# Unread TensorE products with all rows and columns between the first maxima and in the first attention step

## What was changed

The unread products between the first maxima now multiply fp32 tiles with all 128 rows, 128 by 128, instead of bf16 tiles of 48 rows with 512 columns; there are three behind each tile instead of two. In the first step, two such products stand at each of the four places (units 0, 2, 5 and 6) where later steps have products of the step before; they write to the bank of the products with V, before it is first used.

```diff
+            def keep_busy(count, bank):
+                for i in range(count):
+                    pe.matmul(bank[:, 0:P], id_f[:, :], xn[:, 0, :], start=True, stop=True)
...
-                    if not first:
-                        for g, part in BEFORE_AT.get(u, ()):
+                    for g, part in BEFORE_AT.get(u, ()):
+                        if first:
+                            keep_busy(2, bank_o)
+                        else:
                             products(n - 1, (n - 1) % NBUF, (n - 1) % NBUF, g, part)
...
-            def keep_busy(count, rows):
-                for i in range(count):
-                    pe.matmul(bank_s[0], rows[0:ROWS, 0, 0:P], rows[0:ROWS, 0, :], start=True, stop=True)
...
                 elif r > 8:
-                    keep_busy(2, Qs[0])
+                    keep_busy(3, bank_s[0])
             pe.wait_ge(staged[1], 64)
             for r in range(SKEW):
                 max_tile(1, 1, r)
-                keep_busy(2, Qs[0])
+                keep_busy(3, bank_s[0])
```

## What the kernel has to compute

```python
h = _layernorm(x) * (1 + ca) + sa
q, k = apply_rope(h @ Wq.T + bq), apply_rope(h @ Wk.T + bk)    # 16 heads of 8
v = h @ Wv.T + bv
scores = jnp.einsum('bthd,bshd->bhts', q, k) / np.sqrt(8)
attn = jax.nn.softmax(scores, axis=-1)
x = x + ga * (jnp.einsum('bhts,bshd->bthd', attn, v).reshape(B, T, C) @ Wo.T + bo)
h = _layernorm(x) * (1 + cb) + sb
# each expert e of 16, weighted by its share in the top 4 of the router:
acc = acc + (gelu(h @ w1[e] + b1[e]) @ w2[e] + b2[e]) * ce[:, None]
x = x + gb * acc
```

## The kernel as it stood

| | us | share of the span |
|---|---|---|
| median of 3 runs (579.48 to 581.29) | 580.18 | |
| profiled execution, its own time | 580.22 | |
| profiled execution, span | 578.4 | 100% |
| TensorE busy | 542.9 | 94% |
| VectorE busy | 525.7 | 91% |
| ScalarE busy | 472.5 | 82% |
| GpSimd busy | 155.0 | 27% |

### Its profile

How to read it: one execution, slowest core, us unless ns; L and a number is a source line. 1 busy time by engine, 2 the same in 40 slices (tenths; PEclk the granted TensorE clock), 3 DMA queues, 4 the chain that set the end, 5 groups by cost and what they waited for, 6 DMA issues and landing times.

```text
span 578.4 us, 11528 instructions
## 1 busy us (share of the span) xinstructions
PE 542.9 (94%) x4071; PEld 261.4 (45%) x4071; DVE 525.7 (91%) x752; ACT 472.5 (82%) x829; POOL 155.0 (27%) x206
## 2 busy tenths in 40 slices
PE   4868999999999999999999999879899999999996
PEld 3333222222222222222222234358576888888884
DVE  7989899999999999999999977678876999999996
ACT  2540489999999999999999986848766999999995
POOL 3586104422457144423442342000000000000000
PEclk9978599999999999999999999999889999999999
DMA  6169421444235413443244170032146454454322
GB/s 208 48 187 318 82 81 40 104 112 103 54 70 112 112 58 57 111 112 83 46 99 112 58 239 1 6 118 91 27 106 219 138 155 145 137 154 148 102 80 73
DMA packets 52961, 62.25 MB, mean 108 GB/s; under 512 B 7276, under 2 KB 34684, under 8 KB 52904
## 3 DMA queue, kind: packets, MB, share of 16 engines
q1 hardware_dynamic: 50456, 58.37, 37.8%
q10 hardware_dynamic: 2448, 3.15, 1.5%
HBM read 45.46 MB, written 15.99 MB: 106 GB/s over the span
## 4 chain that ended last, share of the span: by engine, by line
PE 61%; DVE 22%; ACT 9%; issue 3%; DMA 2%; POOL 1%; SPq 1%; ACTq 0%; POOLq 0%; DVEq 0%
PE bank_o L1331 24%; PE bank_e L1313 13%; DVE g_sb L1211 11%; PE bank_m L1303 10%; ACT g_hi L917 6%; DVE g_lo L1219 6%; DVE neg_max L1035 2%; PE bank_o L1340 2%; ACT oT L845 1%; DMA cb<-comb_rows 1%; PE bank_m L1492 1%; PE bank_e L1505 1%; PE bank_e L1502 1%; PE bank_m L1494 1%; PE bank_e L1448 1%
## 5 line engine op out<-in xcount | busy, mean ns | idle before, releaser
L1035 DVE TENSOR_REDUCE neg_max<-bank_m 128x1 f32<-128x1024 f32 x256 | 295.4, 1219 | 8.0 <-PE bank_m L1303 4.5
L838 ACT ACTIVATE prob<-bank_e 128x512 f32<-128x512 f32 x480 | 259.0, 597 | 36.0 <-PE bank_e L1313 30.3
L1331 PE MATMUL bank_o<-prob,Vs 128*32 128x256 f32 (+1 forms) x1968 | 159.0, 401 | 0.9
L1303 PE MATMUL bank_m<-Ks,Qs 48*128 48x512 bf16 x512 | 133.9, 397 | 7.8 <-DMA Ks<-k_rows 3.9
L1313 PE MATMUL bank_e<-Qs,Ks 50*128 50x512 bf16 x480 | 128.2, 392 | 0.0
L1211 DVE TENSOR_TENSOR g_sb<-g_sb,cb 128x512 f32<-128x512 f32 x128 | 83.2, 691 | 14.3 <-ACT g_sb L908 7.2
L917 ACT CAST g_hi<-g_sb 128x512 fp32r<-128x512 f32 x128 | 78.4, 623 | 20.0 <-DVE g_sb L1211 14.0
L908 ACT ACTIVATE g_sb<-bank_m,bias 128x512 f32<-128x512 f32 x128 | 85.7, 688 | 6.1 <-PE bank_m L1494 6.0
L1219 DVE TENSOR_TENSOR g_lo<-g_sb,g_hi 128x512 fp32r<-128x512 f32 x128 | 83.1, 690 | 5.9 <-ACT g_hi L917 0.7
L1331 PEld LDWEIGHTS bank_o<-prob,Vs 128*32 128x32 f32 x1968 | 40.8, 108 | 97.8 <-ACT prob L838 81.2
L1313 PEld LDWEIGHTS bank_e<-Qs,Ks 50*128 50x128 bf16 x480 | 27.3, 94 | 101.4 <-ACT prob L838 99.6
(11 more groups left out here) (169 smaller groups left out, 512.2 us busy)
## 6 DMA issues: line engine op xcount, KB each, us to landing
cb<-comb_rows SPq DMA_DIRECT2D x64, 256.0 KB, 3.3
Qs<-q_rows SPq DMA_DIRECT2D x32, 192.0 KB, 4.0
Ks<-k_rows SPq DMA_DIRECT2D x31, 192.0 KB, 4.4
raw_w<-in_w SPq DMA_DIRECT2D x32, 128.0 KB, 2.6
high_rows<-high_w SPq DMA_DIRECT2D x16, 256.0 KB, 2.1
low_rows<-low_w SPq DMA_DIRECT2D x16, 256.0 KB, 2.7
w_hi<-high_rows SPq DMA_DIRECT2D x16, 256.0 KB, 2.7
w_lo<-low_rows SPq DMA_DIRECT2D x16, 256.0 KB, 2.9
```

What stands on the lines that cost most here:

```text
L838: act.activation(prob[:, at:at + wide, :], bank_e[:, bank * TB:(bank + wide) * TB].rearrange("p (a t) -> p a t", t=TB), ACT.Exp, scale=flo ...
L1035: dve.tensor_reduce(neg_max[q][:, r:r + 1], bank_m[r % 2][:, :], AX.X, ALU.max, negate=True).then_inc(max_ok, 1)
L1303: mm = pe.matmul(bank_m[r % 2][:, half * TB:(half + 1) * TB], Qs[q][rows, hh, t * P:(t + 1) * P], Ks[q][rows, hh, :], start=True, stop=True)
L1331: mm = pe.matmul(bank_o[hh * VW:(hh + 1) * VW, cols], Vs[p][:, half * (KT // 2) + at, hh, :], prob[:, (phase * UNITS + u) % RING, cols], s ...
```

## Timing with the edit

Change in run time: -0.38%.

The kernel with the change took 578.20 us (median; 576.23 to 582.17) against 580.70 us before (578.62 to 585.87), measured in turns: ratio 0.9962, 95% interval 0.9945 to 0.9979. It is faster by 0.38%, 2.2 to 2.5 us. The profiled executions are 578.4 us long before and 575.4 us after.

The account below looks back on a forecast made before the run. VectorE paces the first maxima at full clock, TensorE becomes the bound once the clock falls. Tiles 1.1 us plus slow intervals 1.7 us, nothing for the first step's units, make 2.8 us off 580.2: 577.4 us, range 575.8 to 580.0.

Parts of the forecast that it names:

- the two slow intervals: Between groups of products, 69.98 to 73.89 us: 1.96 us each would become 1.11 at full clock, giving 1.7 us.
- what is won there reaches the end of the chain: After the two slow intervals TensorE leads the chain, so the sum of 2.8 us should reach the end.
- the tiles of the first maxima: Eight tiles, 53.60 us to first score: 1.31 us each back to VectorE's 1.14; 1.3 us, of which 1.1 counted.
- the eight products of the first step: Units from 64.06 to 69.98 us: paced by ScalarE as before, the added products fit beside it; gain nothing.
- busy time with 48 rows does not hold the clock: First maxima: TensorE, gapless by 56 us yet at clock 0.50, needs 128-row products to stay at 2.4 GHz; no separate size.
- The other side: Clock falls anyway: eight tiles cost 0.65 us more each, first-step products another 3 us, giving 588 us; slower 0.12.

## Looking back

### Why the prediction was right in its time and off in three of its steps

**Main cause: shown.** The gain in attention comes from TensorE staying at 2.4 GHz from the first maxima through the first attention step. It is the larger part of the 2.5 us: the lead of the new kernel in attention was 1.8 us. The change holds the granted clock at 1.00 from 45 us on; before, it was 0.50 from 54 to 73 us. With the unread products between the maxima put back to the old ones (two of 48 rows) and the eight products in the first step kept, the clock fell again and the kernel took 586.94 us beside 580.19 us before. With the eight left out and the new ones between the maxima kept, the clock held and it took 577.46 us. With the change it was 578.20 us against 580.70 us.

**Step that held: the two slow intervals.** The prediction said that with the clock up, the first two intervals between groups of products with V shrink from 1.96 us to 1.11 and give 1.7 us. They gave 3.91 - 2.22 = 1.69 us (69.98 to 73.89 us before, 69.91 to 72.13 after). It also said that what is won there reaches the end of the chain; the lead was 1.76 us at this point and 1.7 us at the last step of attention.

**Mis-sized: the tiles of the first maxima.** The prediction took 1.1 us off them, with a tile of 1.09 us on TensorE under VectorE's 1.14. The three unread products did take 0.86 us as read from the rows, but the tile's own two took 0.32 us on the chain, not the estimated 0.22. At 1.18 to 1.19 us TensorE paces all tiles, also the six that ran at full clock before. Those six (from the tile with index 9 to index 15) took 7.12 us instead of 6.41, the eight after them 9.50 instead of 10.42, and the new kernel had begun the six 0.3 us earlier (46.91 us against 47.23): 0.3 - 0.7 + 0.9 is 0.5 us, as the first scores show (64.06 - 63.59 = 0.47). The 0.3 us arose ahead of the changed code and are not the change's doing, so the tiles themselves gave 0.2 us. With two products a tile instead of three the pace was VectorE's 1.14 us, and the first score came at 62.12 us instead of 63.59, 0.25 us of this again from an earlier start.

**Mis-sized: the eight products of the first step.** The prediction said that they fit beside ScalarE's work and cost nothing. They stood on the chain, 4 x 0.64 us, and the stretch from the first score to the first products with V grew from 5.92 to 6.32 us. Without them it is 5.13 us, now at ScalarE's pace: eight exponentials stand on the chain for 4.03 us. In the kernel before, the chain of this stretch was TensorE at half clock and VectorE, not ScalarE as the prediction had it. So the clock alone would have given 0.8 us here, which the prediction put at nothing, and the eight products took 1.2 us.

**Wrong reason: "busy time with 48 rows does not hold the clock".** The prediction put the fall down to the rows, since TensorE was busy without a gap at 56 us and yet at half clock. But the clock had fallen earlier, between 53 and 54 us, after stretches in which TensorE was busy only 1.43 of 2.00 us; the gapless stretch came after the fall. Four 48-row products a tile, which leave no gap, held the clock at 1.00 and took 578.12 us. What a row of the slow stretch shows is that such products did not bring the clock back. It is no evidence on what holds it.

**What told the variants apart: open.** Three products of 48 rows fell (590.19 us) and two of 128 held (577.54 us), although the profile's windows have TensorE as good as equally busy with them (3.79 and 3.74 of 4.00 us from 48 to 52 us). One of 128 rows fell too (586.79 us). By the chain of waits, which counts a product only until the next can begin, the two are not equal: a tile with its unread products held TensorE for 0.86 us of VectorE's 1.14 with three of 48 rows, and for 0.96 us with two of 128. By that count busy time alone agrees with every outcome. The 128-row products here are fp32 with 128 columns, the others bf16 with 512, so rows, type and weight loads were changed together; whether any of them counts beside the busy time was not taken apart. The Trainium skill, page "TensorE: Matmul & The Clock Gate", section "Part 1: The HAM clock gate (the "warmup" mystery)", says that the clock has two states and follows how busy TensorE has been. The traces agree on the two levels, 0.50 and 1.00, and the outcomes agree with busy time as the chain counts it, not as the windows do.

**What made up the difference.** The terms gave 0.47 - 0.40 + 1.69 = 1.76 us where 2.8 was forecast, and the lead at the last step of attention is 1.7 us; without the 0.3 us of head start it would be 1.4. The measured 2.5 us in the medians (580.70 - 578.20), and 3.0 us in the profiled executions, are larger by what came later, among the experts. There the clock fell to half at 408 and 428 us before and not after, and this was forecast by no step. The stretch behind attention took 200.6 us before and 199.3 us after; over all eight traces it is 199.1 to 199.8 us in the three without such falls and 200.6 to 202.0 us in the five with them. What sets them off was not tested. Holding the clock in attention does not prevent them: with two unread 128-row products a tile the clock held in attention, the second step's turn of the sums came 1.5 us before that of the full change, and the stretch behind attention took 202.0 us. The forecast time, 577.4 us, is near the measured one partly by luck, since this made up for the terms that were too large.

**The other side, as the prediction put it: the number was met, not its terms.** It gave 588 us for the case in which the clock falls all the same, from 0.65 us more for each of eight tiles with three 128-row products at half clock, and 3 us for the products of the first step. The variants in which the clock fell took 586.79 to 590.19 us. But none of them had three 128-row products a tile at half clock, so the first term was not measured. The second was too small: with the eight products at half clock, the stretch from the first score to the first products with V took 10.6 us instead of 5.9, 4.7 us more.

### What to carry to other kernels

Before adding unread products to hold TensorE's clock, read what the engine did ahead of the fall, not during the slow stretch, and vary one thing at a time: rows, type, columns or count. Compare busy time by the chain as well as by the windows. Take the smallest count that holds the clock and still leaves the tile under the pace of the engine that waits for it: here two products a tile gave the earliest first score, with one the clock fell, and the third only cost. Before a difference in the total is put down to the change, compare the stretches ahead of it and behind it, where the code is the same: here they made 0.3 and 1.3 us of the 3.0 between the two profiles. Products that don't hold the clock are paid twice, at half speed and on the chain.

### What the runs showed of the hardware that was not expected

- From half clock, work without a gap was not enough to return: with three 48-row products a tile TensorE was busy 2.00 of 2.00 us from 54 us on, and the clock was still 0.50 at 86 us, after the eight 128-row products and four groups of products with V. With two 48-row products a tile and the eight in the first step it was 0.50 until 78 us and 1.00 at 80 us, after two groups of products with V.
- The same two 48-row products of a tile took 0.22 us on the chain behind 48-row unread products and 0.32 us behind fp32 ones of 128 rows. Why was not tested.
- The mean clock over the span differs between executions of one kernel: it is 0.994 in 12 runs of the changed kernel (median 578.3 us) and 0.985 in three (median 581.9 us). It does not order all times: four runs with 0.990 took 576.2 to 577.8 us. Where the clock fell in the runs without a kept trace is not recorded.
